# Five of 51 key tiles per unit take their exponentials on VectorE, and their sums eight tiles later

**Profile.** How to read it: one execution, slowest core, us unless ns; L and a number is a source line. 1 busy time by engine, 2 the same in 40 slices (tenths; PEclk the granted TensorE clock), 3 DMA queues, 4 the chain that set the end, 5 groups by cost and what they waited for, 6 DMA issues and landing times.

```text
span 1095.9 us, 17299 instructions
## 1 busy us (share of the span) xinstructions
PE 921.5 (84%) x5769; PEld 281.9 (26%) x5769; DVE 228.6 (21%) x414; ACT 838.3 (76%) x990; POOL 161.8 (15%) x488
## 2 busy tenths in 40 slices
PE   5775556539999999999999999999999999998696
PEld 3434414411111111111111111111111111114353
DVE  5656366440001000100100100010010002003576
ACT  2444026009999999999999999999999999994111
POOL 3742113101111111111111111111111111110000
PEclk8967666759999999999999999999999999998899
DMA  7352010015003201400410130041022002000000
GB/s 257 115 109 64 0 49 0 1 48 107 21 1 49 45 1 18 75 1 1 64 30 1 30 63 1 1 72 22 1 39 54 1 1 74 1 1 1 0 1 20
DMA packets 20560, 39.37 MB, mean 36 GB/s; under 512 B 3158, under 2 KB 17624, under 8 KB 18824
## 3 DMA queue, kind: packets, MB, share of 16 engines
q1 hardware_dynamic: 20500, 38.48, 16.4%
HBM read 32.01 MB, written 6.46 MB: 35 GB/s over the span
## 4 chain that ended last, share of the span: by engine, by line
ACT 36%; issue 32%; PE 15%; DVE 9%; POOL 3%; ACTq 2%; DMA 2%; SPq 0%; DVEq 0%; POOLq 0%
ACT prob L541 34%; PE ps L1007 2%; DMA k_dram<-shared 2%; PE ps L1133 2%; PE ps L1123 1%; ACTq L537 1%; ACTq L535 1%; DVE prob L708 1%; POOL rs L396 1%; PE ps L1241 1%; PE ps L1147 1%; PE ps L1220 1%; PE ps L1154 1%; PE ps L1026 1%; PE ps L1221 1%
## 5 line engine op out<-in xcount | busy, mean ns | idle before, releaser
L541 ACT ACTIVATE prob<-ps 128x1024 f32<-128x1024 f32 x816 | 748.9, 1517 | 11.0 <-PE ps L1123 11.0
L1133 PE MATMUL ps<-prob,vst 128*32 128x512 f32 x3264 | 435.1, 606 | 2.7 <-PE ps L1123 2.2
L1123 PE MATMUL ps<-qaug,kbuf 64*128 64x512 bf16 x1632 | 315.0, 388 | 53.6 <-issue 6.1
L1123 PEld LDWEIGHTS ps<-qaug,kbuf 64*128 64x128 bf16 x1632 | 77.2, 93 | 507.9 <-ACT prob L541 495.3
L433 POOL COPY vst<-vaug 128x32 f32 x408 | 86.2, 211 | 682.8 <-PE ps L1133 663.3
L832 DVE COPY osb<-ps 128x512 f32 (+1 forms) x8 | 5.5, 692 | 621.9 <-PE ps L1133 621.7
L1133 PEld LDWEIGHTS ps<-prob,vst 128*32 128x32 f32 x3264 | 64.6, 108 | 100.4 <-POOL vst L433 87.8
L1007 PE MATMUL ps<-osb,kbuf 128*128 128x256 f32 x112 | 40.6, 535 | 24.5 <-ACT osb L498 21.9
L557 ACT ACTIVATE prob<-ps 128x512 f32<-128x512 f32 x18 | 10.7, 597 | 49.2 <-PE ps L1220 49.2
L1007 PEld LDWEIGHTS ps<-osb,kbuf 128*128 128x128 f32 x112 | 29.4, 272 | 35.3 <-ACT osb L498 26.6
L457 ACT ACTIVATE kbuf<-ps,kbias 128x384 f32<-128x384 f32 x17 | 9.9, 581 | 36.3 <-POOL kbuf L385 14.4
(11 more groups left out here) (186 smaller groups left out, 496.2 us busy)
## 6 DMA issues: line engine op xcount, KB each, us to landing
kbuf<-k_dram SPq DMA_DIRECT2D x96, 204.0 KB
k_dram<-shared SPq DMA_DIRECT2D x17, 288.0 KB, 2.3
qaug<-q_dram SPq DMA_DIRECT2D x24, 64.0 KB
kbuf<-in_c_krows SPq DMA_DIRECT2D x8, 165.8 KB
kbuf<-in_ctxT SPq DMA_DIRECT2D x1, 960.0 KB, 8.5
kbuf<-in_ctxT SPq DMA_DIRECT2D x1, 898.0 KB, 10.5
kbuf<-in_ctxT SPq DMA_DIRECT2D x1, 768.0 KB, 7.6
q_dram<-qp SPq DMA_DIRECT2D x2, 384.0 KB, 2.6
```

Source lines behind the costliest of these rows:

```text
L541: act.activation(prob[:, a, :, :], ps[:, 2 * (a % 3):2 * (a % 3) + 2, :], ACT.Exp)\
L1123: ins = mm(ps[:, 2 * (a % 3) + i, :], kbuf[half(i), u % 2, a % 2, key:key + P], qaug[half(i), 2 * u + a % 2, :], start=True, stop=True)
L1133: ins = mm(ps[32 * h:32 * h + 32, 6, :], vst[:, tile, h, :], prob[:, 2 * tile + h // 2, h % 2, :], start=(g == 0 and tile == 0), stop=(g = ...
```

**Old kernel.**

- median of 3 runs: 1094.92 us
- the profiled execution, its own time: 1097.72 us
- its span in the trace: 1095.9 us
- mean granted TensorE clock: 0.929 of full
- busy: TensorE, ScalarE, VectorE, GpSimd: 921.5, 838.3, 228.6, 161.8 us
- exponentials of the scores (L541): 816, from 245.8 to 995.8 us
- in 700 to 800 us: TensorE, ScalarE, VectorE, GpSimd busy: 93.28, 99.66, 4.74, 11.61 us
- granted TensorE clock in 700 to 800 us: 1.00

**Task.**

```python
q = _split_heads(query @ Wq + bq)
k = _split_heads(key @ Wk + bk)
v = _split_heads(value @ Wv + bv)
logits = jnp.einsum('bhqd,bhkd->bhqk', q, k) / jnp.sqrt(jnp.float32(DH))
logits = logits + mask * -1000000000.0
attn = jax.nn.softmax(logits, axis=-1)
out = jnp.einsum('bhqk,bhkd->bhqd', attn, v)
```

**Modification.** Tiles 6, 15, 24, 33 and 42 of each unit are no longer given to ScalarE. The logits are now scaled by log2(e) times 2^23 at the queries, the mask and the bound, and ScalarE undoes that with `scale` in its activation. For the five tiles VectorE adds a bias to the scores and writes them as integers (`ebits`), takes the mantissa bits and the exponent bits out, and evaluates a polynomial of the mantissa, multiplied by the power of two (`epoly`). The sums of such a tile stand eight tiles later in the order of TensorE (`serial`). ScalarE's, VectorE's and GpSimd's loops over tiles are written out without loop instructions.

```diff
+DVE_TILES = (6, 15, 24, 33, 42)
+DVE_BEHIND = 8
-        prob = sb("prob", [P, STEPS, 2, 512])
+        prob = sb("prob", [P, RING, HG, 512])
+        ebits = sb("ebits", [P, HG, 512], I32)
+        epoly = sb("epoly", [P, HG, 512])
...
+        serial = [t for t in range(KT) if t not in DVE_TILES]
+        for t in DVE_TILES:
+            serial.insert(t + DVE_BEHIND, t)
...
-            with act.Fori(0, UNITS * NG) as g:
-                for a in range(STEPS):
-                    act.wait_ge(s("scores"), g * STEPS + (a + 1))
-                    if a % 2 == 0:
-                        act.wait_ge(s("p_free"), g * GT + (a // 2 + 1))
-                    act.activation(prob[:, a, :, :], ps[:, 2 * (a % 3):2 * (a % 3) + 2, :], ACT.Exp)\
-                       .then_inc(s("s_free"), 1)
+            for i in range(UNITS * N_ACT):
+                n = act_tile(i)
+                if i >= RING:
+                    act.wait_ge(s("p_free"), RING + turn(act_tile(i - RING)) + 1)
+                for a in range(2):
+                    step = 2 * n + a
+                    act.wait_ge(s("scores"), step + 1)
+                    act.activation(prob[:, i % RING, 2 * a:2 * a + 2, :], ps[:, 2 * (step % 3):2 * (step % 3) + 2, :],
+                                   ACT.Exp, scale=1.0 / LOG2).then_inc(s("act_exp"), 1)
...
+            def exp_tile(i):
+                n = dve_tile(i)
+                if i:
+                    dve.wait_ge(s("dve_exp"), i)
+                for a in range(2):
+                    step = 2 * n + a
+                    dve.wait_ge(s("scores"), step + 1)
+                    dve.tensor_scalar(ebits[:, 2 * a:2 * a + 2, :], ps[:, 2 * (step % 3):2 * (step % 3) + 2, :],
+                                      EXP_BIAS, 0.0, ALU.add, ALU.max).then_inc(s("dve_bits"), 1)
+                dve.wait_ge(s("dve_bits"), 2 * i + 2)
+                mant, bits, poly = emant, ebits[:, :, :], epoly[:, :, :]
+                link(dve.tensor_scalar(mant.bitcast(I32), bits, MANTISSA, ONE_BITS, ALU.bitwise_and, ALU.bitwise_or))
+                dve.tensor_scalar(bits, bits, EXPONENT, None, ALU.bitwise_and)
+                if i:
+                    dve.wait_ge(s("p_free"), RING + turn(dve_tile(i - 1)) + 1)
+                link(dve.scalar_tensor_tensor(poly, mant, POLY[3] / POLY[4], mant, ALU.add, ALU.mult))
+                link(dve.scalar_tensor_tensor(poly, poly, POLY[2] / POLY[4], mant, ALU.add, ALU.mult))
+                link(dve.scalar_tensor_tensor(poly, poly, POLY[1] / POLY[4], mant, ALU.add, ALU.mult))
+                dve.scalar_tensor_tensor(poly, poly, POLY[0] / POLY[4], bits.bitcast(F32), ALU.add, ALU.mult)\
+                    .then_inc(s("dve_exp"), 1)
...
             pe.wait_ge(s("keys_in0"), LOAD)
-            for a in range(4):
-                scores(0, a)
-            for g_all in range(UNITS * NG):
-                group(g_all)
+            scored = 0
+            for k in range(UNITS * KT):
+                u, at = divmod(k, KT)
+                ahead = u * KT + max(t for t in serial[:at + 1] if t not in DVE_TILES) + 3
+                while scored < min(ahead, UNITS * KT):
+                    scores(scored)
+                    scored += 1
...
+                if at == 0:
+                    pe.wait_ge(s("o_free"), u + 1)
+                sums(k)
+                if at == 0 and u:
...
+                    denominators(u - 1)
```

More of the change, by code:

```diff
@@ L11 @@
+import math
 from contextlib import ExitStack
@@ L18 @@
 U16 = mybir.dt.uint16
+I32 = mybir.dt.int32
 ACT = mybir.ActivationFunctionType
@@ L36 @@
 GT = 3
+RING = 3
 NG = KT // GT
-STEPS = 2 * GT
 UNITS = NB * NHG
@@ L47 @@
 BOUND_MAX = 60.0
+LOG2 = 1.4426950408889634 * 2.0 ** 23
+MASK_PAD, MASK_MAX = 1e10, 1e37
+POLY = (0.50996422, 0.31201604, 0.16661338, -0.00212521, 0.01353417)
+EXP_BIAS = (127.0 + math.log2(POLY[4])) * 2.0 ** 23
+MANTISSA, ONE_BITS, EXPONENT = 0x7FFFFF, 0x3F800000, 0x7F800000
+DVE_TILES = (6, 15, 24, 33, 42)
+DVE_BEHIND = 8
 K_PART = (0, 0, 0, 1, 1, 2)
@@ L76, in build @@
         vaug = sb("vaug", [P, KT, XH, DH])
-        vst = sb("vst", [P, GT, HG, 32])
-        prob = sb("prob", [P, STEPS, 2, 512])
+        vst = sb("vst", [P, RING, HG, 32])
+        prob = sb("prob", [P, RING, HG, 512])
         osb = sb("osb", [P, UNITS, TB])
+        ebits = sb("ebits", [P, HG, 512], I32)
+        epoly = sb("epoly", [P, HG, 512])
         ctxT = kbuf[:, 0, :, :].rearrange("p a s -> p (a s)").bitcast(F32)
@@ L177, in build @@
         state = sb("state", [P, NB * NC + 1, 256])
+        emant = state[:, 0:2 * HG, :].rearrange("p a b -> p (a b)").rearrange("p (h t) -> p h t", h=HG)
         ln_r = sb("ln_r", [P, NC, D])
@@ L241, in build, with act_count, dve_count, act_tile @@
         LAST = SKV - (KT - 1) * P
+        serial = [t for t in range(KT) if t not in DVE_TILES]
+        for t in DVE_TILES:
+            serial.insert(t + DVE_BEHIND, t)
+        place = [serial.index(t) for t in range(KT)]
+        act_tiles = [t for t in range(KT) if t not in DVE_TILES]
+        N_ACT, N_DVE = len(act_tiles), len(DVE_TILES)
+        def act_count(n):
+            return n // KT * N_ACT + sum(t < n % KT for t in act_tiles)
+        def dve_count(n):
+            return n // KT * N_DVE + sum(t < n % KT for t in DVE_TILES)
+        def act_tile(i):
+            return i // N_ACT * KT + act_tiles[i % N_ACT]
+        def dve_tile(i):
+            return i // N_DVE * KT + DVE_TILES[i % N_DVE]
+        def turn(n):
+            return n // KT * KT + place[n % KT]
         block = ctx.enter_context(nc.Block())
@@ L425, in _ @@
             pool.wait_ge(s("v_zero"), 1)
[L426 to L435, removed]
+            for k in range(UNITS * KT):
+                u = k // KT
+                head = u % NHG * HG
+                pool.wait_ge(s("p_free"), k + 1)
+                pool.tensor_copy(vst[:, k % RING, :, 0:DH], vaug[:, serial[k % KT], head:head + HG, :])\
+                    .then_inc(s("v_staged"), 1)
             for n in range(2 * NB):
@@ L530, in _ @@
                 act.activation(bound[:, :], bound[:, :], ACT.Exp, scale=0.5).then_inc(s("bound"), 1)
-            act.sem_inc(s("s_free"), 3)
             act.wait_ge(s("x1T_sb"), NB)
-            with act.Fori(0, UNITS * NG) as g:
-                for a in range(STEPS):
-                    act.wait_ge(s("scores"), g * STEPS + (a + 1))
-                    if a % 2 == 0:
-                        act.wait_ge(s("p_free"), g * GT + (a // 2 + 1))
-                    act.activation(prob[:, a, :, :], ps[:, 2 * (a % 3):2 * (a % 3) + 2, :], ACT.Exp)\
-                       .then_inc(s("s_free"), 1)
+            for i in range(UNITS * N_ACT):
[7 more added lines that the diff above has]
+                                   ACT.Exp, scale=1.0 / LOG2).then_inc(s("act_exp"), 1)
             for b in range(NB):
@@ L568, in link @@
                 dve.wait_ge(s("dve_order"), order[0])
-            dve.memset(mk[:, 0, :], 3e29).then_inc(s("mask_clear"), 1)
+            dve.memset(mk[:, 0, :], MASK_PAD).then_inc(s("mask_clear"), 1)
             dve.memset(ctxT[:, SKV:SP], 0.0).then_inc(s("ctx_pad"), 1)
@@ L607, in _ @@
             link(dve.tensor_scalar(viol[0:KT, 1:2], mkmin[:, :], 0.0, 0.0, ALU.is_ge, ALU.is_equal))
-            link(dve.tensor_scalar(mk[:, 1, :], mk[:, 0, :], -1e9, None, ALU.mult))
+            link(dve.tensor_scalar(mk[:, 1, :], mk[:, 0, :], -1e9 * LOG2, -MASK_MAX, ALU.mult, ALU.max))
             link(dve.tensor_copy(mkp[:, 0, :], mk[:, 1, :]))
@@ L639, in _ @@
             link(dve.tensor_reduce(dist[:, NG:NG + 1], dist[:, 0:NG], AX.X, ALU.max))
-            link(dve.tensor_scalar(dist[:, NG:NG + 1], dist[:, NG:NG + 1], 1.02, None, ALU.mult))
+            link(dve.tensor_scalar(dist[:, NG:NG + 1], dist[:, NG:NG + 1], 1.02, LOG2 ** -2, ALU.mult, ALU.mult))
             def norm_stats():
@@ L758, in _ @@
                     dve.wait_ge(s("q_out"), 16 * b)
-                link(dve.tensor_scalar(z1[:, :], ps[:, 0, :], xb[:, 0:1], float(DH) ** -0.5, ALU.add, ALU.mult))
+                link(dve.tensor_scalar(z1[:, :], ps[:, 0, :], xb[:, 0:1], float(DH) ** -0.5 * LOG2, ALU.add, ALU.mult))
                 split3(lambda i: qp[:, i, :], z1[:, :], z2[:, :], "q_parts")
@@ L782, in _ @@
                     dve.tensor_scalar(flag[:, :], vsum[:, :], 0.0, None, ALU.is_gt).then_inc(s("flag"), 1)
-                link(dve.tensor_scalar(mneg[:, b, :], bound[:, :], -1.0, -BOUND_MAX, ALU.mult, ALU.max))
+                link(dve.tensor_scalar(mneg[:, b, :], bound[:, :], -LOG2, -BOUND_MAX * LOG2, ALU.mult, ALU.max))
                 if b:
@@ L830, in normalise @@
             def normalise(u):
-                dve.wait_ge(s("p_free"), u * KT + (KT + GT))
-                dve.tensor_copy(osb[:, bass.ds(u, 1), :], ps[:, 6, :]).then_inc(s("o_free"), 1)
+                dve.wait_ge(s("p_free"), RING + u * KT + KT)
+                dve.tensor_copy(osb[:, u, :], ps[:, 6, :]).then_inc(s("o_free"), 1)
```

(68 more changed lines are left out.)

**After the run.** New time over old: 1.0083, so slower.

The changed kernel takes 1103.78 us (median of 4 runs, 1099.91 to 1104.63) where the kernel before takes 1094.91 us (4 runs, 1093.97 to 1096.25). The ratio is 1.0083 with a 95% interval of 1.0061 to 1.0105: slower, by 8.9 us or 0.8%. The profiled execution took 1099.91 us, with a span of 1098.0 us.

The account below looks back on a forecast made before the run. The prediction took ScalarE to bound the attention loop, TensorE close behind. Per unit, 9.17 us saved less 5.25, 3.16 and 1.0 us lost gave -0.2 us, so nothing was left: 1094 us, range 1072 to 1111.

Parts of the forecast that it names:

- That ScalarE bounds the loop and TensorE follows closely: Attention loop: ScalarE's 816 exponentials fill 749 us, 1.83 us a tile, almost without idle time; TensorE needs an estimated 1.63 us.
- The gaps: ScalarE idle time per unit in the attention loop: 5.25, 3.16 and 1.0 us lost, against 9.17 us saved.
- The first gap: At each of five VectorE tiles, next scores wait behind an older tile's sums: ScalarE loses about 1.05 us.
- the second: Right after, the preceding VectorE tile's late sums delay the next scores 0.99 us, 0.79 us lost, at four of five.
- The gap at a unit's end: At a unit's end in the attention loop, last late sums and denominators cost perhaps 1.0 us more.
- the sum: Attention loop, per unit: 9.17 - 5.25 - 3.16 - 1.0 = -0.2 us.
- the pace: ScalarE in the attention loop: a lone exponential needs 1.02 us instead of 0.92.
- That VectorE keeps up: VectorE in the attention loop: reads, mask operations, four steps at 2.29 us and waits take 14.7 us, in a 16.5 us period.
- The way to slower that was named: VectorE's integer mask operations run at 2.3 us, it needs 17 us a tile, and the kernel takes about 1110 us.
- So nothing is left, hence 1094 us: Whole kernel: the attention loop's savings and losses leave -0.2 us a unit, so 1094 us; 0.14 chance of the same.

**Why the prediction was wrong.**

The forecast was 1094 us, no change, in a range of 1072 to 1111 us; the kernel took 1103.8 us, 0.8% slower. The main cause of the slowdown is a load that starts too late. VectorE clears a buffer, and the clear releases the loads of the output weights. It stands in VectorE's program behind the loop over units, which the change filled with exponentials, and moved from 913 to 986 us. The weights landed at 996.6 us; TensorE had been idle for 6.9 us and then ran its 32 projection matmuls in 6.1 us instead of 3.8. With the clear alone put back ahead of the last unit's exponentials the kernel took 1093.2 us, against 1103.8 for the change and 1094.8 for the kernel before; with the clear alone delayed in the kernel before, that took 1110.1 us.

**That ScalarE bounds the loop and TensorE follows closely.** Right. ScalarE's idle time ahead of the exponentials rose from 11.0 to 68.2 us, and all of it ended with scores from TensorE.

**The gaps: 1.05 us lost at each VectorE tile, 0.79 us more at four of five, 1.0 us at a unit's end, against 9.17 us saved.** The mechanism was right and one term too large. The first gap comes while VectorE holds two of the three places of PSUM and TensorE is in the sums of an older tile; the second comes where the late sums of the preceding VectorE tile stand ahead of the next scores. The first measured 0.95 us, and the lone exponential after it takes 0.10 us longer, as counted. The second measured 0.45 us: TensorE packed its work more tightly, 2.39 us from one tile's first scores over two sums to the next scores (600.67 to 603.06 in the trace) instead of 2.6 (the 1.63 that was estimated for a tile and 0.99 for the late sums), and two exponentials filled 1.94 us of it. That is 0.34 us less than the 0.79 counted, four times a unit. The gap at a unit's end measured 1.00 us, as counted, but 0.34 us of it was there before the change. What the sum had too little of is the pace: 736 exponentials took 683.8 us, and at the pace before, 748.9 us for 816, they would take 675.5; that is 1.0 us a unit, half of it counted. The sum said -0.2 us a unit; the loop gained 8.4 us, 1.05 us a unit. Moving the late sums one tile further, out of the way of those scores, took 32 gaps of 0.45 us away and gave 1079.5 us, 13.7 us less than with the clear alone put back.

**That VectorE keeps up.** Right. A tile took it 1.22 us for each read of PSUM, 1.23 us for each operation on the bits and 2.30 us for each step of the polynomial, and it stood idle 2.2 us ahead of its next tile. The way to slower that was named, operations on integers at half the pace, didn't happen. With the clear put back and two polynomial steps left out, 4.6 us a tile, the kernel took 1092.8 us, against 1093.2 us with the steps.

**So nothing is left, hence 1094 us.** This is the step that failed. The sum went over the loop and stopped at its last exponential. It put at nothing what lies behind it, and left out what VectorE does there in its own program order: the late clear cost 7.0 us of waiting and 2.3 us of a slower projection. The trace of the kernel before couldn't show the clear waiting behind exponentials, but it did show the clear at 913 us, the load behind it (11 us from clear to landing) and the projection at 995.6 us that needs it, which is all that the sum would have taken. That the kernel with the clear put back, 1093.2 us, is near the forecast of 1094 is luck in part: the sum had the loop 1.6 us longer than before, it was 8.4 us shorter, and by the medians only 1.6 us of that was left at the end of the kernel.

**What became of the loop's 8.4 us.** The exponentials end 9.0 us earlier. With the clear put back the first projection starts only 5.9 us earlier: it used to start 2.0 us ahead of the end of the last exponential, ahead of the last three tiles' sums, and now stands ahead of the very last sums, 1.1 us behind that end. About 3 us are given back there. The second projection starts only 4.8 us earlier: two matmuls ahead of it, for the denominators, took 2.08 us at a granted clock of 0.50 behind 4.45 us of idle time, where they took 1.12 at 1.00 behind 2.75 us before. Both are read from the traces, and no run tried them alone. In the changed kernel the wait for the weights then takes 7.0 us and the slow projection 2.3. The projection so ends at 1002.8 us against 999.4 before, 3.4 us late.

The two profiled executions differ by only 2.2 us, where the medians differ by 8.9: one is 2.8 us above its median, the other 3.9 below. In the traces the second projection took 5.63 us before, with a granted clock of 0.50 in its first 3 us, and 3.82 us after, at 1.00, which gives 1.8 us of the 3.4 back. Whether the late clear has a part in that isn't shown: it took 3.82 us in both traces with a late clear and also in that with the sums one tile later, and 5.74 and 5.75 us in the other two with the clear put back. What varies from run to run behind the loop wasn't traced.

**The clock behind the wait.** Behind 6.9 us of idle time the granted clock is 0.50, the level of 1.2 GHz, in the first part of the first projection (997 to 1001 us) and 1.00, 2.4 GHz, again behind it (1003 to 1008 us); without the wait it is 1.00 all through. The same 32 matmuls take 6.11 and 3.84 us, 2.3 us for the clock on top of the wait. The Trainium skill, TensorE: Matmul & The Clock Gate, in "Part 1: The HAM clock gate", says that the array falls back to 1.2 GHz when it idles; by that rule a wait costs more than its length, and at this projection the trace agrees: 0.50 from 992 to 996 us, while TensorE did nothing.

**What to carry to other kernels.**

Before giving an idle engine new work, look at what already stands behind it in its program: small instructions that release a load or another engine become late, although nothing in them changed and none was on the path. Take the time from each such release to its first use from the trace (here 82 us, 11 of them for the load; the new work delayed the release by 72 us while the use came 6 us earlier). And where one engine's order interleaves two kinds of work, where an extra piece stands can be worth as much as the piece: here the same sums one tile later were worth 14 us, though VectorE then had no idle time left ahead of its tiles.

**What the runs showed of the hardware that was not expected.**

GpSimd's small copies grew from 0.21 us to a mean of 0.69 us, and their total from 86 to 279 us, though nothing in them changed. The changed kernel's timeline shows when:

```profile
590.19 2.29 DVE L887 SCALAR_TENSOR_TENSOR epoly<-epoly,state 128x2048 f32<-128x2048 f32 x1
591.67 0.88 POOL L465 COPY vst<-vaug 128x32 f32<-128x32 f32 x1 [1.45 <-PE ps L1203]
592.51 2.29 DVE L888 SCALAR_TENSOR_TENSOR epoly<-epoly,state 128x2048 f32<-128x2048 f32 x1
593.50 1.37 POOL L465 COPY vst<-vaug 128x32 f32<-128x32 f32 x1 [0.95 <-PE ps L1203]
```

A copy that starts during a step of the polynomial ends 0.07 us after that step does: at 592.55 behind 592.48, at 594.87 behind 594.80. It seems to be held until VectorE's instruction is over. The Trainium skill, GPSIMD Engine Reference, "1. Specifications", names contention for shared SBUF interfaces with VectorE instructions that run in a 2-port mode or have two SBUF inputs; these steps have two, and the trace agrees. The operations on the bits have one SBUF input and hold a copy as well: one that starts at 586.95 us, during such an operation, ends at 588.01, 0.06 us after it; in which mode they run no trace here shows. A copy that starts at 584.56 us, while VectorE reads PSUM, takes 0.21 us as before. With two steps left out the copies' mean fell to 0.43 us and the kernel's time stayed the same (1092.8 against 1093.2 us), so no cost of it is seen here.

The 32 matmuls of a projection took anything from 3.8 to 6.1 us in these traces, by the clock that they were granted. With the clear delayed in the kernel before, the first projection took 6.09 us instead of 3.81 and the second 3.82 instead of 5.63, so of 13.0 us lost at the first, 11.8 are left at the end of the trace; the medians differ by 15.3.
